# Eight-core graph network: a fourth VectorE comparison per head in one layer, another order of the ELU in another

## What was changed

In the middle layer (`LC`) tiles 3, 7, 10 and 13 of a head are compared by VectorE, where it was tiles 3, 8 and 13. In the first layer (`LA`), in each head but the first, ScalarE takes the exponential of the head before behind the Sign of tile 4, where it was behind the place of tile 6 (which is a compared tile and has no Sign), and VectorE joins the ELU behind tile 5, where it was behind tile 4.

```diff
-    END_AT, EXP_AT, ELU_AT = 2, 6, 4
+    END_AT, EXP_AT, ELU_AT = 2, 4, 5
...
-    DIRECT = {LA: (6, 13), LC: (3, 8, 13)}
+    DIRECT = {LA: (6, 13), LC: (3, 7, 10, 13)}
```

## What the kernel has to compute

```python
    # layer 0, first part; layer 2 is the same with 4 heads, and without the ELU
    e = jax.nn.leaky_relu(f1[..., :, None] + f2[..., None, :], ALPHA)   # ALPHA = 0.2
    e = jnp.where(mask[:, None, :, :], e, NEG)
    att = jax.nn.softmax(e, axis=-1)
    hp = jnp.einsum('bhij,bhjd->bhid', att, h)
    hp = jax.nn.elu(hp)
    ...
    # layer 1: maximum over the neighbours, two products, layer norm
    # layer 3: mean over the neighbours, two products, leaky relu
```

## The kernel as it stood

| What | us |
|---|---|
| Time, median of 3 runs (983.63 to 984.25) | 984.06 |
| Profiled execution, its own time | 984.05 |
| Profiled execution, span of the slowest core (core 3) | 981.9 |
| Spans of the eight cores | 949.9 to 981.9 |
| VectorE busy over the span | 631.7 |
| TensorE matmul busy | 501.9 |
| ScalarE busy | 432.4 |
| GpSimd busy | 274.8 |
| GpSimd's key product (L492), once per head of the first layer, from the third head on | 4.23 to 4.24 each |
| VectorE's waits for TensorE ahead of the copy of sums (L853), 200 to 380 us | 3.5 in all |
| The same in the middle layer, 800 to 930 us | 6.2 in all |

### One profiled run, no edit

How to read it: one execution, slowest core, us unless ns; L and a number is a source line. 1 busy time by engine, 2 the same in 40 slices (tenths; PEclk the granted TensorE clock), 3 DMA queues, 4 the chain that set the end, 5 groups by cost and what they waited for, 6 DMA issues and landing times.

```text
span 981.9 us, 17693 instructions; the slowest of 8 cores (949.9 to 981.9 us)
## 1 busy us (share of the span) xinstructions
PE 501.9 (51%) x7721; PEld 475.6 (48%) x7721; DVE 631.7 (64%) x1215; ACT 432.4 (44%) x381; POOL 274.8 (28%) x238
## 2 busy tenths in 40 slices
PE   1555777787878576768511000000003168878498
PEld 0444777786877566668411000000003068878477
DVE  2768899999999968999361221111101949988755
ACT  1676998988889712000040000000000249899222
POOL 3001011100112213361707777778850000000000
PEclk9788899979999779889856555555556579988889
DMA  8593011101110000000012222211120021010001
GB/s 248 168 330 123 2 45 45 45 11 36 45 45 3 2 1 1 1 1 1 9 44 55 55 53 54 53 53 48 45 75 1 0 88 43 5 45 3 1 6 38
DMA packets 20578, 47.32 MB, mean 48 GB/s; under 512 B 7041, under 2 KB 13122, under 8 KB 16914
## 3 DMA queue, kind: packets, MB, share of 16 engines
q1 hardware_dynamic: 14706, 35.14, 11.5%
q0 software_dynamic: 5792, 11.03, 4.3%
HBM read 42.70 MB, written 3.45 MB: 47 GB/s over the span
## 4 chain that ended last, share of the span: by engine, by line
DVE 31%; ACT 22%; POOL 16%; PE 13%; issue 8%; DMA 5%; another core or an unknown queue 3%; SPq 0%; DVEq 0%; ACTq 0%
ACT big L628 17%; POOL big L532 15%; DVE big L1092 5%; DVE big L930 4%; PE ps L1329 3%; PE ps L1465 3%; DVE cand L905 2%; DMA Agg<-in_adj 2%; PE ps L1331 2%; DVE Zs L854 2%; DVE Zs L853 2%; DVE stats L742 1%; POOL maxima L520 1%; DMA xcbuf<-in_adj 1%
## 5 line engine op out<-in xcount | busy, mean ns | idle before, releaser
L628 ACT ACTIVATE big<-Rb,q 128x2048 int8<-128x2048 f32 x164 | 312.5, 1987 | 1.3 <-PE ps L1336 1.1
L1329 PE MATMUL ps<-Vbuf,big 128*128 128x132 f16 x2432 | 253.9, 233 | 85.0 <-DVE big L930 47.1
L1329 PEld LDWEIGHTS ps<-Vbuf,big 128*128 128x128 fp8e4 x2432 | 238.7, 104 | 90.9 <-issue 45.6
L1331 PE MATMUL ps<-Vbuf,AT 128*128 128x66 f16 x2432 | 251.8, 202 | 0.0
L1331 PEld LDWEIGHTS ps<-Vbuf,AT 128*128 128x128 fp8e4 x2432 | 233.4, 103 | 0.0
L532 POOL DMA_INDIRECT big<-table,listbuf x149 | 148.7, 998 | 67.6 <-issue 39.9
L492 POOL TENSOR_TENSOR Agg<-A,iota 128x2048 f16<-128x2048 fp8e4 x16 | 64.8, 4050 | 353.7 <-DVE big L930 202.4
L930 DVE TENSOR_TENSOR big<-big,AT 128x512 int32<-128x512 int32 x192 | 148.1, 804 | 18.5 <-ACT big L628 17.3
L1149 DVE TENSOR_REDUCE xcbuf<-big 128x128 f32<-128x1280 f32 (+10 forms) x16 | 34.4, 2152 | 171.2 <-DMA big<-table,listbuf 171.2
L1434 PE MATMUL ps<-ident,Agg 128*128 128x128 f32 x16 | 3.2, 350 | 218.4 <-DVEq L1177 218.4
L704 ACT ACTIVATE Vbuf<-ps 128x512 f32<-128x512 f32 x8 | 4.7, 596 | 243.1 <-PE ps L1434 227.2
(11 more groups left out here) (239 smaller groups left out, 815.0 us busy)
## 6 DMA issues: line engine op xcount, KB each, us to landing
Rb<-rrows SPq DMA_DIRECT2D x12, 1024.0 KB, 6.3
xcbuf<-in_adj SPq DMA_DIRECT2D x8, 1024.0 KB, 11.4
Agg<-in_adj SPq DMA_DIRECT2D x4, 1024.0 KB, 10.9
Vbuf<-in_adj SPq DMA_DIRECT2D x4, 1024.0 KB, 10.7
big<-table,listbuf POOLq DMA_INDIRECT x149
table<-Hn SPq DMA_DIRECT2D x4, 256.0 KB, 2.8
out<-X SPq DMA_DIRECT2D x8, 128.0 KB, 1.8
big<-in_L_gnn_a SPq DMA_DIRECT2D x1, 256.0 KB, 3.4
```

Source lines behind the costliest of these rows:

```text
L628: act.activation(ours[n % RING].bitcast(I8), Rb[:, u, :], ACT.Sign, bias=q[:, jb, h:h + 1], scale=-1.0).then_inc(s["sg"], 1)
L1329: pe.matmul(two, mine[:, at], v[:, Gc:3 * Gc], start=jb == 0 and i % 2 == 0, stop=jb == T - 1, skip_group_check=True)
L1331: ins = pe.matmul(two[:, 0, :], A_turned[:, jb, at], v[:, 0:Gc], start=False, stop=jb == T - 1, skip_group_check=True)
```

## Timing with the edit

About level: a run takes 0.5% more time than it did.

| | before | after |
|---|---|---|
| Time, median of 10 runs each, us | 984.02 | 989.61 |
| Ratio, 95% interval | | 1.005 (1.0035 to 1.0065) |

The change makes the kernel slower: 0.005 of 984.0 is 4.9 us, with an interval of 3.4 to 6.4 us. In many executions, of whatever kernel, the cores of one die lose 10 to 25 us between the two layers looked at here, and such runs are left out of the ratio. The profiled execution after took 1008.3 us for that reason (span 1006.3 us on core 1), so core 3 is read here, as before; its span was 983.7 us.

The account below looks back on a forecast made before the run. It took the middle layer to be paced by a loop through ScalarE and VectorE, and VectorE to be nearly saturated in the first layer. 984.1 + 8.5 - 5.5 = 987.1 us, range 982.5 to 990.5.

Parts of the forecast that it names:

- a loss of 8.5 us: First layer: six heads at 1.4 us each lose time; the last head's loss is hidden.
- a gain of 5.5 us: Middle layer: the loop runs three times, each losing one Sign of 1.9 us; about 5.5 us in all.
- The middle layer's loop: Middle layer: ScalarE's rounding, eight Signs and VectorE's work up to the split set the pace; one Sign less saves 1.9 us.
- VectorE's extra 1.28 us: Middle layer: comparing tile 10 too, VectorE is busy 26.3 of 26.4 us a head, so it just fits.
- The last head, which the forecast left at TensorE's pace: Middle layer: after three passes of the loop, the last head goes at TensorE's pace.
- The first layer's wait: First layer: tile 5's Sign comes behind ScalarE's wait; VectorE waits 1.3 us and the next step begins 1.4 us later.
- The way to 981.0 us: First layer's VectorE order has unseen slack, exponential costs only 0.4 us a head; middle layer gains 5.5 us. Faster: chance 0.15.
- That little absorbs it: First layer: GpSimd's key product, holding back the next head's tile 1, starts behind VectorE's tile 15 and shifts along.
- The last head: First layer: VectorE's wait for TensorE's sums, up to 3.5 us, should hide the last head's loss.

## Afterwards

### Why the prediction was right, and which term was off

The kernel became 0.5% slower (ratio 1.005, interval 1.0035 to 1.0065; 984.0 to 989.6 us). The main cause is the first layer's new order: with that order alone, the four cores of the die with the shorter spans took 962.1 us instead of 952.1, 10.0 us more. The middle layer's fourth compared tile alone took 5.7 us off them. The two add up to a loss of 4.3 us, and the measured ratio is worth 4.9 us. The forecast was 987.1 us, slower with a chance of 0.67, from a loss of 8.5 us and a gain of 5.5 us.

- The middle layer's loop: right, in mechanism and size. The forecast said that the pace is a loop (ScalarE rounds, makes eight Signs, VectorE finishes the head and splits), that taking the Sign of tile 10 out of it saves one Sign of 1.90 us, and that VectorE's extra 1.28 us just fits. The period from rounding to rounding fell from 28.26 to 26.36 us twice, and the stretch from the layer's first Sign to the first reading of sums, which holds the loop's first pass, from 33.79 to 31.89 us: three times 1.90 us. The last head, which the forecast left at TensorE's pace, gave another 0.34 us (24.92 to 24.58 us between the last two readings of sums), 6.04 us in all. VectorE had waited 2.84 us a head for three Signs and now waits for some 0.07 us; it was busy for 25.95 of 26.36 us, so little more was to be had this way. That it is the loop and not the load was shown by comparing tiles 3, 7, 8 and 13 instead, nearly the same work on each engine (ScalarE 23.94 us a head in both cases, VectorE 26.06 against 25.95) with no Sign taken from the loop: ratio 1.0014 (0.9985 to 1.0043), period still 28.26 us. The Trainium skill (Perfetto Trace Analysis, Identifying the Most-Contended Engine) would first lighten the engine with the highest occupancy. Before the change that was ScalarE, 25.77 of 28.30 us, and lightening it by a Sign at the wrong place gave nothing. The Trainium skill (Perfetto Trace Analysis, Optimization Strategy) also says to find the gaps of that engine and what blocks it in them. Here ScalarE's gap ahead of the rounding, 2.53 us, was a wait for VectorE's split, and VectorE in its turn had waited for Signs: that is the loop.
- The first layer's wait: right. ScalarE makes the exponential of the head before once VectorE has left its input in `finish_head`. The forecast said that moving the exponential from behind tile 6's place to behind tile 4 puts the Sign of tile 5 behind ScalarE's wait for `finish_head`, so that VectorE waits 1.3 us for it, and that, with the join of the ELU no longer filling that place, a head takes 1.4 us more. VectorE waited 1.26 us, and the period rose from 31.35 to 32.80 us. The exponential moved alone cost 6.2 us on those cores, the join moved alone nothing (ratio 1.000, 0.9961 to 1.0039), both together 10.0 us: with the exponential early, the join is what could have filled the wait, and moving it out as well made up the rest. The way to 981.0 us, by which the later exponential would cost only 0.4 us a head, is out: the exponential's place cost 0.91 us a head by itself and 1.45 us with the join moved.
- That little absorbs it, since GpSimd's key product shifts along: right. The product started 19.31 us after the exponential before (282.14 - 262.83 us) and 20.65 us after it now (287.25 - 266.60 us), and in both traces VectorE's mask of tile 1 ended 0.55 to 0.56 us behind the product's end. That is 1.34 of the 1.45 us; the other 0.11 us is the product's own length, 4.35 us after and 4.24 us before. Ahead of the last head two products follow each other, 8.48 us long before and 8.58 us after, and that period grew alike, from 34.99 to 36.45 us. No run took the product away, so how much of a late Sign it hides is read from the traces only.
- The last head: this step was wrong. The forecast let the wait of VectorE for TensorE's sums, up to 3.5 us, hide the last head's loss, and counted six heads, 8.5 us. The last head lost 1.36 us on core 3 like the others, seven in all: 10.1 us with the new order alone. The wait was no slack. It was 3.2 us before and 3.3 us after, for TensorE was itself held up by VectorE's tiles earlier in the head: its longest wait for one grew from 4.7 to 6.2 us, in the lines below. From the end of that wait TensorE went through to the sums without another listed wait, and VectorE read them 13.35 us later before (342.50 to 355.85 us) and 13.47 us later after (350.41 to 363.88 us).

Waits on core 3 between 328 and 372 us, around the last head of the first layer (engine, line, for whom; total, times, longest), before and then after:

```profile
PE ps L1329 <- DVE big L930: 4.7, 1, 4.7
...
DVE Zs L853 <- PE ps L1331: 3.2, 1, 3.2
```

```profile
PE ps L1329 <- DVE big L930: 6.7, 2, 6.2
...
DVE Zs L853 <- PE ps L1331: 3.3, 1, 3.3
```

With seven heads the loss would have been 8.5 x 7/6 = 9.9 us and the forecast 984.1 + 9.9 - 5.5 = 988.5 us. The loss was forecast 1.6 us too small and the gain 0.2 to 0.5 us too small, so the two misses partly cancel, which is luck.

### What to carry to other kernels

Where engines go round in a loop once per head, ask of an instruction between which two waits it stands: work taken from the stretch that closes the loop gives its full time (1.9 us a head here), the same work taken from the stretch ahead of a wait gives nothing. Before an instruction that waits for another engine is moved earlier in an in-order engine, look at what then comes behind its wait, and who needs that first; here one 1.9 us Sign did, for an engine that had no time to spare. A wait at the end of a stage is slack only if the engine waited for wasn't itself fed late by the one that waits.

### What the runs showed of the hardware

- VectorE's mask of a tile (L930, both inputs in SBUF) takes 0.68 us alone and took 3.50 us when it started at 283.43 us, 1.29 us into GpSimd's product (282.14 us, 4.24 us long). It ended 0.55 us after the product. So the late Sign of tile 1 seems to cost nothing by itself: after the change VectorE waited 1.20 us for it instead of 0.76, and the mask was correspondingly shorter, 3.07 us. The Trainium skill (SBUF — State Buffer, Who interferes with whom) says that a VectorE instruction with two SBUF inputs contends with a GpSimd instruction that reads SBUF, and that issue order decides which of them is blocked. The trace agrees in these two cases, where the mask came second. The product, too, was longer where VectorE's mask of tile 0 was running as it began: 4.24 us, and 3.85 us where tile 0's Sign was late and VectorE stood idle (with the exponential moved alone).

GpSimd and VectorE on core 3, before and then after:

```profile
282.14 4.24 POOL L492 TENSOR_TENSOR Agg<-A,iota 128x2048 f16<-128x2048 fp8e4 x1 [27.12 <-DVE big L930]
283.43 3.50 DVE L930 TENSOR_TENSOR big<-big,AT 128x512 int32<-128x512 int32 x1 [0.76 <-ACT big L628]
```

```profile
287.25 4.35 POOL L492 TENSOR_TENSOR Agg<-A,iota 128x2048 f16<-128x2048 fp8e4 x1 [28.46 <-DVE big L930]
289.09 3.07 DVE L930 TENSOR_TENSOR big<-big,AT 128x512 int32<-128x512 int32 x1 [1.20 <-ACT big L628]
```

- The stages with a fixed order of compute repeat to some hundredths of a microsecond: the middle layer's second and third periods were 28.25 to 28.28 us on all eight cores of the kernel before, while the stretch between the two layers differed by over 20 us between the cores of one run. A change of a few microseconds is better read from the periods than from eight-core times.
